# A graph kernel of two message-passing layers: edge arrays loaded behind the weights, and one lap that prepares two node tiles

**Profile.** The page is one execution under the profiler, slowest core; times in us unless marked ns, Lnnn a source line. Parts: engine busy times, 40 slices in busy tenths (PEclk is TensorE's granted clock), DMA queues, the critical chain, the costliest instruction groups (busy, mean ns, idle before and its releaser), DMA issues. The chain is left out here.

```text
span 7580.2 us, 105678 instructions
## 1 busy us (share of the span) xinstructions
PE 5359.4 (71%) x19402; PEld 3452.3 (46%) x19402; DVE 4394.2 (58%) x12127; ACT 2438.0 (32%) x7721; POOL 5055.3 (67%) x5351
## 2 busy tenths in 40 slices
PE   8999777777777777566565567775666666666664
PEld 3444454444444444443343344444555555555553
DVE  8871777777433333545555544335666666666667
ACT  2333111111111121000000000004666666666666
POOL 0000777777777777777777777774777777777774
PEclk9999999999999998777777776667999999999998
DMA  4345444444444455555555553332333333333333
GB/s 165 147 166 184 155 147 147 146 147 147 144 154 152 157 159 174 149 150 146 148 148 147 150 137 114 110 111 79 106 106 106 106 106 106 105 106 105 106 106 102
DMA packets 430068, 1012.61 MB, mean 134 GB/s; under 512 B 160632, under 2 KB 226552, under 8 KB 404773
## 3 DMA queue, kind: packets, MB, share of 16 engines
q0 software_dynamic: 253824, 693.66, 32.8%
q1 hardware_dynamic: 119986, 187.65, 7.4%
q10 hardware_dynamic: 56176, 130.43, 4.8%
HBM read 786.26 MB, written 225.08 MB: 133 GB/s over the span
## 5 line engine op out<-in xcount | busy, mean ns | idle before, releaser
L1049 POOL DMA_INDIRECT gathered_f<-table_f,index x1708 | 1633.0, 956 | 689.9 <-issue 480.7
L1859 POOL DMA_INDIRECT gathered_z<-z_table,index x1804 | 1710.3, 948 | 559.0 <-issue 448.7
L1454 POOL DMA_INDIRECT gathered_b<-table_b,index x1708 | 1622.0, 950 | 529.1 <-issue 478.0
L1602 PE MATMUL ps_sum_b<-gathered_b,match_b 128*128 128x257 f32 x3416 | 1308.1, 533 | 793.0 <-DMA gathered_b<-table_b,index 563.1
L1602 PEld LDWEIGHTS ps_sum_b<-gathered_b,match_b 128*128 128x128 f32 x3416 | 819.8, 260 | 1265.8 <-issue 631.9
L1236 PE MATMUL ps_sum_f<-gathered_f,match_f 128*128 128x257 f32 x3416 | 971.1, 414 | 534.2 <-DMA gathered_f<-table_f,index 489.9
L1996 PE MATMUL ps_o<-gathered_z,probT 128*128 128x258 f32 x3608 | 1024.1, 434 | 355.5 <-ACT probT L1905 355.5
L1236 PEld LDWEIGHTS ps_sum_f<-gathered_f,match_f 128*128 128x128 f32 x3416 | 638.9, 200 | 920.7 <-DMA gathered_f<-table_f,index 524.7
L1507 DVE TENSOR_TENSOR acc_b<-acc_b,ps_sum_b 128x257 f32 x854 | 361.4, 423 | 1112.6 <-PE ps_sum_b L1602 1089.0
L1996 PEld LDWEIGHTS ps_o<-gathered_z,probT 128*128 128x128 f32 x3608 | 717.8, 209 | 563.3 <-ACT probT L1905 456.1
L1110 DVE TENSOR_TENSOR acc_f<-acc_f,ps_sum_f 128x257 f32 x854 | 361.1, 423 | 954.8 <-PE ps_sum_f L1236 940.2
(11 more groups left out here) (270 smaller groups left out, 5916.3 us busy)
## 6 DMA issues: line engine op xcount, KB each, us to landing
table_f<-acc_b ACTq DMA_DIRECT2D x98, 1024.0 KB, 4.2
table_b<-acc_b SPq DMA_DIRECT2D x98, 1024.0 KB, 4.8
feat_b<-in_edge_attr_dram SPq DMA_DIRECT2D x66, 781.2 KB
gathered_z<-z_table,index POOLq DMA_INDIRECT x1804
gathered_f<-table_f,index POOLq DMA_INDIRECT x1708
gathered_b<-table_b,index POOLq DMA_INDIRECT x1708
slots_sb_a<-sorted_f SPq DMA_DIRECT2D x456, 8.0 KB
z_table<-z_row SPq DMA_DIRECT2D x49, 129.0 KB, 2.1
```

The source lines that it names most:

```text
L1049: pool.indirect_dma_start(gathered[:, q, u, 0:D], None, rows_of_f, bass.IndirectOffsetOnAxis(ap=index[:, q, u:u + 1], axis=0)).then_inc(la ...
L1454: pool.indirect_dma_start(gathered[:, q, u, 0:D], None, rows_of_b, bass.IndirectOffsetOnAxis(ap=index[:, q, u:u + 1], axis=0)).then_inc(la ...
L1602: last = nc.tensor.matmul(ps_sum[:, q % SUM_BANKS, 0:COUNT + 1], match[:, q, u, :], gathered[:, q, u, 0:COUNT + 1], start=(u == 0), stop=( ...
L1859: pool.indirect_dma_start(gathered[:, q, u, 0:DENOM + 1], None, z_table.ap(), bass.IndirectOffsetOnAxis(ap=index[:, q, u:u + 1], axis=0)). ...
```

**Old kernel.**

- time, median of 3 runs: 7582.95 us (7581.57 to 7586.11)
- the profiled execution, its own time: 7582.12 us
- its span: 7580.2 us
- mean granted TensorE clock: 0.879
- TensorE busy: 5359.4 us (71%)
- GpSimd busy: 5055.3 us (67%)
- VectorE busy: 4394.2 us (58%)
- ScalarE busy: 2438.0 us (32%)

**Task.**

```
def layer0(x):                                   # relational messages, both ways
    proj_f = einsum('ni,rio->rno', x, Wf)        # a table of 16 x 256 per node
    proj_b = einsum('ni,rio->rno', x, Wb)
    m_f = segment_sum((proj_f[etype, src] + forward_bias) / indeg[dst], dst)
    m_b = segment_sum((proj_b[etype, dst] + backward_bias) / outdeg[src], src)
    s = x @ loop_weight
    return s + s + self_bias + m_f + m_b

def layer1(h):                                   # attention over the incoming edges
    z = h @ W.T
    e = leaky_relu(z[src] @ a_src + z[dst] @ a_dst + e_feat @ a_e, 0.2)
    alpha = segment_softmax(e, dst)
    return segment_sum(alpha * z[src], dst)

x = layernorm(x + layer0(x))
x = layernorm(x + layer1(x))
```

**Modification.** SyncE waits for the last piece of the forward weights (the semaphore of the fourth piece, both halves of it) before it issues the edge arrays and everything behind them on its queue. In the backward pass, lap 33 prepares tile 33 and then tile 34, nine groups later; each lap behind it prepares the tile one above its own number; the rest prepares tile 48 alone, between its groups, and nothing is prepared behind the rest. The work is the same in all.

```
--- before.py
+++ after.py
@@ -326,6 +326,7 @@
 
             @block.sync
             def _(sp):
+                sp.wait_ge(w_piece[len(w_piece) - 1], 16 * KC)
                 sp.dma_start(src_i, src.rearrange("(p c) -> p c", c=EC)).then_inc(inputs_landed, 16)
                 sp.dma_start(dst_i, dst.rearrange("(p c) -> p c", c=EC)).then_inc(inputs_landed, 16)
                 sp.dma_start(type_i, edge_type.rearrange("(p c) -> p c", c=EC)).then_inc(inputs_landed, 16)
@@ -1348,6 +1349,16 @@
                 turn0 = TURNS_BEFORE[1]
                 block = behind.enter_context(nc.Block())
 
+                def tiles_at(lap, m):
+
+                    twice = FEAT_LAPS
+                    if not isinstance(lap, int):
+                        return [(lap if lap is not late_lap[0] else lap + 1, m)]
+                    found = [(lap if lap <= twice else lap + 1, m)]
+                    return found + ([(lap + 1, m - 9)] if lap == twice else [])
+
+                late_lap = [None]
+
                 def laps(eng, one_lap, rest):
 
                     one_lap(0)
@@ -1356,7 +1367,9 @@
                     for lap in range(FEAT_LAPS, FEAT_LAPS + 5):
                         one_lap(lap)
                     with eng.Fori(FEAT_LAPS + 5, LAPS) as lap:
+                        late_lap[0] = lap
                         one_lap(lap, True)
+                        late_lap[0] = None
                     rest()
 
                 @block.sync
@@ -1428,15 +1441,15 @@
                     def one_lap(lap, late=False):
                         for m in range(STRIP):
                             stage(lap * LAP + m // RING, m % RING)
-                            if m == 1:
-                                load_x(lap)
+                            for tile, at in tiles_at(lap, m):
+                                if at == 1:
+                                    load_x(tile)
 
                     def rest():
                         for m in range(LAST):
                             stage(LAPS * LAP + m // RING, m % RING)
-                            if m == 1:
-                                load_x(LAPS)
-                        load_x(LAPS + 1)
+                            if m == 0:
+                                load_x(LAPS + 1)
                         act.wait_ge(staged[(LAST - 1) % RING], 2 * TURNS_M)
                         for q in range(LAST - RING, RING):
                             act.sem_inc(staged[q], 1)
@@ -1543,8 +1556,9 @@
                                 add(lap * LAP + m // RING, m % RING - 1)
                             elif m or not fixed or lap:
                                 add(lap * LAP + (m // RING - 1), RING - 1)
-                            if m in (3, 5, 7, 9):
-                                prepare(lap, (m - 3) // 2)
+                            for tile, at in tiles_at(lap, m):
+                                if at in (3, 5, 7, 8 if isinstance(lap, int) and at < m else 9):
+                                    prepare(tile, min((at - 3) // 2 + (at == 8), 3))
                             if m in (4, 6, 13, 15) and not late and (not fixed or lap < FEAT_LAPS):
                                 dot(lap, m // 9, m in (6, 15))
                             if fixed and lap == FEAT_LAPS + 4 and m in (12, 13, 14, 15):
@@ -1564,16 +1578,13 @@
                                 add(LAPS * LAP + m // RING, m % RING - 1)
                             else:
                                 add(LAPS * LAP + (m // RING - 1), RING - 1)
-                            if m in (3, 5, 7):
-                                prepare(LAPS, (m - 3) // 2)
+                            if m in (2, 3, 5, 6):
+                                prepare(LAPS + 1, (2, 3, 5, 6).index(m))
                         add(LAPS * LAP + 1, LAST - 1 - RING)
                         dve.wait_ge(added[LAST - 1 - RING], 2 * TURNS_M + 1)
                         for q in range(LAST - RING, RING):
                             dve.sem_inc(matched[q], 1)
                             dve.sem_inc(added[q], 1)
-                        prepare(LAPS, 3)
-                        for k in range(4):
-                            prepare(LAPS + 1, k)
 
                     laps(dve, one_lap, rest)
 
@@ -1607,8 +1618,9 @@
                     def one_lap(lap, late=False):
                         for m in range(STRIP):
                             sum_group(lap * LAP + m // RING, m % RING)
-                            if m == 1:
-                                loop_product(lap)
+                            for tile, at in tiles_at(lap, m):
+                                if at == 1:
+                                    loop_product(tile)
                             if isinstance(lap, int) and lap == FEAT_LAPS + 4 and m == 4:
                                 pe.wait_ge(a_rows_landed, 16 * GC)
                                 for c in range(GC):
@@ -1620,12 +1632,11 @@
                     def rest():
                         for m in range(LAST):
                             sum_group(LAPS * LAP + m // RING, m % RING)
-                            if m == 1:
-                                loop_product(LAPS)
+                            if m == 0:
+                                loop_product(LAPS + 1)
                         pe.wait_ge(summed[LAST - 1 - RING], 2 * TURNS_M + 1)
                         for q in range(LAST - RING, RING):
                             pe.sem_inc(summed[q], 1)
-                        loop_product(LAPS + 1)
 
                     laps(pe, one_lap, rest)
 
```

**After the run.** Run time stayed within half a per cent, up by 0.19%.

The changed kernel takes 7597.62 us (median of 16 runs, 7595.95 to 7600.88) against 7582.9 us before (16 runs, 7577.77 to 7587.37): ratio 1.0019, 95% interval 1.0012 to 1.0026. It is 14.7 us slower, which is 1.6 us beyond the top of the predicted range.

What follows compares the result with a forecast made beforehand. VectorE's start was taken to set stage one: 7582.95 + 11 (late edge arrays) - 7 (end of the backward pass) + 0.5 (lap 33) gave about 7587.5 us, 8 times in 10 between 7578 and 7596.

Steps and rivals of the forecast that it cites:

- VectorE's start, not the weights, sets the first stage: Stage one: earlier weights only lengthen TensorE's wait at the counts; whatever the edge arrays lose goes into the time in full.
- the weights land at 16 to 22 us: Start of the kernel: the 4.2 MB of forward weights, at an estimated 300 GB/s alone, land at 16 to 22 us.
- the size of the arrays' delay: Stage one: 2.4 MB of edge arrays take another 22 us, VectorE starts at about 43 instead of 31.8: plus 11 us.
- The way to a slower kernel: Stage one: edge arrays drag on to 55 us and TensorE's first tiles run at the lower clock, together 7600 us.
- The end of the backward pass: Behind the last sum: with tile 48 prepared between the groups, the wait for preparation falls away but for some tenths: minus 7 us.
- Lap 33 with its two tiles: Backward pass: about 4 us more work on engines waiting for gathers, one ScalarE stall: plus 0 to 2 us, say 0.5.
- The feared loss of clock: Stage one, in the slower case: after waiting over 30 us at the counts, TensorE does its first tiles at the lower clock.

**Why the prediction was wrong.**

The main cause of the slower time is that the edge arrays arrive late. In the first stage TensorE multiplies the node tiles with the forward weights; it cannot go past its 16th tile before VectorE has counted the edges, and VectorE's counting hardly pauses from its first array on (in the changed kernel it was busy for 49.0 of the 53 us from 230 to 283 us). The change moved VectorE's first work on the arrays from 31.75 to 49.87 us and made it wait 2.5 us more for stores of zeros issued behind them: the counts came 20.5 us later, the forward pass started 20.6 us later, and the shorter end of the backward pass gave back 6.8 us. The wait ahead of the arrays, put alone into the kernel before, made it 19.6 us slower. The other half of the change, the node tiles prepared at other places in the laps of the backward pass, made it 6.1 us faster by itself, with an interval that just reaches no difference.

The forecast was 7587.5 us, between 7578 and 7596, no change of 0.2%; measured were 7597.62 us, 14.7 us slower. That this is 0.19%, and so still no change of 0.2%, is luck: half a microsecond more and the kernel would have been slower by 0.2%. Point by point:

- That VectorE's start, not the weights, sets the first stage was right. TensorE got its weights 21.7 us sooner and waited 53.3 us at the counts in place of 6.7. With the laps changed, the arrays loaded first and the weights held behind them, TensorE started 3.5 us later than in the kernel before, and the kernel took 7565.98 us against 7577.67 with the laps changed alone.
- That the weights land at 16 to 22 us was right: 16.7 us.
- **The step that failed is the size of the arrays' delay, plus 11 us; it was 20.5 us.** The forecast was that VectorE starts at about 43 us; it started at 49.87. It took the arrays' rate from the kernel before, 112 GB/s in a stretch where little else ran, and let them have the DMA engines to themselves for 22 us behind the weights. They do take 22.2 us alone: that was measured with ScalarE's first stores of the table held back until the arrays were in (7586.14 us). But weights that land early also let TensorE and ScalarE start early, and the 1 MB stores of their products (the table of the forward pass) fell into the same stretch: 5.22 MB on ScalarE's queue beside 2.60 MB on the arrays' queue, and the arrays took 33.1 us. These 11 us were missed. Behind them 2.5 us for the stores of zeros were missed too; they stand behind the arrays on the same queue, and VectorE must have them before it goes on. Against that, the arrays were issued at 16.7 us, some 4 us sooner than the 21 us that the forecast's 43 less 22 us stands for: 11 + 11 + 2.5 - 4 is the 20.5 us measured.
- The way to a slower kernel that the forecast named, arrays that drag on to 55 us with a lower clock on top, came half true: they dragged on, to 49.87 us.
- The end of the backward pass, minus 7 us, was right: 6.8 us in the trace. The medians with the laps changed alone give 6.1 us, in which what the laps cost is taken off.
- Lap 33 with its two tiles, plus 0 to 2 us, agrees in size but is not settled. The forecast had ScalarE stall once for VectorE's last step on the first tile; it stalled twice, 11.02 us for that step on tile 33 and 10.25 us for the same step on tile 34. GpSimd's waits for an index added up to 5.5 us in 220 us around that lap, against 2.4 us in the kernel before; the longest was 0.93 us. Over the backward pass the distance grew by 1.4 us, but with the laps as before and only the load changed the pass took 2151.9 us from first to last gather, against 2148.4 before and 2149.8 after: the passes differ by more than this term.
- The feared loss of clock was no part of the difference. The first six matmul records of the count sums took 5.47 us after a wait of 6.7 us in the kernel before and 5.47 us after one of 53.3 in the changed one: TensorE ran them at the lower clock in both.

The measured terms, 20.6 - 6.8 + 1.4, sum to 15.2 us, against 14.7 by the medians. They come from the two profiled executions, which are 13.8 us apart: the rest of the distance went in the normalization stage, from its first product to the first gather of the attention pass, which took 98.4 us before and 97.2 us after. The forecast has no term for that stage, and it took between 96.9 and 98.4 us in the six kernels, whichever part was changed.

Why the arrays, alone, need 22 us was not tested; their shape offers a reason. Alone they kept 30.4% of the 16 DMA engines busy on average, as much as 4.9 engines, and moved 118 GB/s. The Trainium skill, "DMA: Bandwidth & Descriptors", section "Why a DMA increments its semaphore by 16 and not by 1", says that such a transfer is cut over the largest number of engines up to 16 that divides the outermost sizes of both its sides, and that it goes to the lowest-numbered ones; by that rule 125 rows make 5. The share of 30.4% agrees with that number; no run here loaded the arrays in another shape. The Trainium skill, "DMA: Bandwidth & Descriptors", section "Queues, rings and completion order", says that an engine takes turns between the queues that have work for it, packet by packet. The traces agree that the two queues share: 22.2 us alone and 33.1 beside the table's stores; how they take turns no run here shows.

**What to carry to other kernels.**

When a load is put behind another, ask what the earlier one sets going: the engines that it frees soon store their own results, and the moved load meets that traffic instead of an empty queue. When two engines start together and meet at a signal, find the one that is waited for there, and load for it first; here the arrays loaded first and the weights behind them took 11.7 us off the kernel with the changed laps, with the same bytes moved. A wait put on a queue delays everything behind it on that queue, so look for the last of those transfers that somebody needs.

**What the runs showed of the hardware that was not expected.**

What TensorE's pause at the counts cost in clock did not grow with its length. In the kernel that loads the arrays first TensorE came without a pause, the granted clock was 1.00, its higher level of 2.4 GHz, and the first six matmul records of the count sums took 2.82 us. In the five kernels in which it paused they took 4.19 us after 6.5 us (laps changed alone), 5.47 after 6.7 (the kernel before), 5.04 after 24.9 (stores held back), 4.97 after 53.3 (the wait ahead of the arrays alone) and 5.47 after 53.3 (the changed kernel). There the sums began at the lower level, 1.2 GHz (granted clock 0.50 from 284 to 291 us in the changed kernel, and 1.00 from 291 to 320 us). The shortest pauses thus cost 1.4 and 2.65 us beyond themselves in these records alone.

The weights alone on the engines moved at 336 to 389 GB/s between 4 and 15 us of the changed kernel and had all landed at 16.7 us; beside the arrays, in the kernel before, TensorE still waited for a piece of the same 4.2 MB at 38.8 us. The arrays were usable 22.15 us after they were issued with nothing beside them (22.89 - 0.74, in the kernel that loads them first) and 31.0 us beside the weights (31.75 - 0.74, in the kernel before). A transfer that kept about 5 of the 16 engines busy held back one that alone filled nearly all of them, and was held back by it. The engines were not full all that time: from 21 to 26 us of the kernel before the two queues kept 27.6% and 4.6% of them busy, with weights still missing, and ScalarE's eight loads of weights took 34.06 us to issue in place of 7.79 in the changed kernel. What held the weights there is not shown.
